# The last value batch of a unit in one piece behind chunk 2 of the next unit, and the copy of the value bank behind exponential 5

## The diff under test

Behind tile 5 stand both halves of the last value batch of the unit before, and none behind tile 7. ScalarE copies the value bank behind exponential 5 instead of 7. Everything else keeps its place.

```diff
--- before.py
+++ after.py
@@ -38,6 +38,7 @@
 BATCH = 4
 NBATCH = KT // BATCH
 PV_AT = 1
+LAST_AT = 5
 LATE = 2
 PBUFS = 16
 STBUFS = 3
@@ -533,8 +534,11 @@
                         b, half = j // BATCH - LATE, j // 2 % 2
                         if b >= 0 and exp:
                             pv_batch(s, t, b, half)
-                        if b < 0 and prev:
+                        if b < 0 and prev and j < LAST_AT:
                             pv_batch(s - 1, 1 - t, NBATCH + b, half)
+                        if j == LAST_AT and prev:
+                            pv_batch(s - 1, 1 - t, NBATCH - 1, 0)
+                            pv_batch(s - 1, 1 - t, NBATCH - 1, 1)
 
             step(-1, 0, exp=False, prev=False, aux_max=False, aux_sum=False)
 
@@ -698,7 +702,7 @@
                     wait(act, st_full, item_base(s) + item + 1)
                     wait(act, pv_done, NBATCH * s + j // BATCH + 1 - PBUFS // BATCH)
                     nc.scalar.activation(probs[:, j % PBUFS, :], st[:, (1 + item) % STBUFS, :], ACT.Exp, scale=0.25).then_inc(st_taken, 1)
-                    if j == BATCH + PV_AT + 2 and prev:
+                    if j == LAST_AT and prev:
                         copy_pv(s)
 
             aux(-1, 1, 0, 0, True, False)
```

## What the kernel has to compute

```python
x0 = x                                     # (1, 4096, 256) float32
xn = _layernorm(x0)
# attention: 16 heads of 16 columns, 4096 queries and keys
qkv = (xn @ Wqkv + bqkv).reshape(b, s, 16, 48)
scores = einsum('bqhd,bkhd->bhqk', q, k) / sqrt(16)
attn = softmax(scores, axis=-1)
o = einsum('bhqk,bkhd->bqhd', attn, v).reshape(b, s, 256)
# experts: 8, each 256 -> 1024 -> 256 with an exact gelu; argmax routes a token to one of them
ffn = one_hot(argmax(xn @ wr + br)) . (gelu(xn @ w1 + b1) @ w2 + b2)
return x0 + (o @ Wout + bout) + ffn
```

## Baseline

| | before |
|---|---|
| median of 3 runs | 3111.61 us (3110.38 to 3116.57) |
| the profiled execution | 3109.28 us, span 3107.4 us |
| TensorE matmuls (PE) | 2964.5 us busy, 95% |
| VectorE (DVE) | 2504.2 us, 81%; reduction of a chunk (L828) x2048, 1214 ns, 172.4 us idle ahead of it |
| ScalarE (ACT) | 2436.4 us, 78%; exponential (L700) x4096, 596 ns |
| GpSimd (POOL) | 428.1 us, 14% |
| value matmuls (L512) | x16384, 66.4 us idle ahead of them, 46.2 of it released by GpSimd's `v_unit` (L961) |
| granted TensorE clock | 0.988 of full speed over the span |

### One profiled run, no edit

The page is one execution under the profiler, slowest core; times in us unless marked ns, Lnnn a source line. Parts: engine busy times, 40 slices in busy tenths (PEclk is TensorE's granted clock), DMA queues, the critical chain, the costliest instruction groups (busy, mean ns, idle before and its releaser), DMA issues. The chain is left out here.

```text
span 3107.4 us, 99055 instructions
## 1 busy us (share of the span) xinstructions
PE 2964.5 (95%) x27826; PEld 1262.1 (41%) x27826; DVE 2504.2 (81%) x2663; ACT 2436.4 (78%) x4786; POOL 428.1 (14%) x1275
## 2 busy tenths in 40 slices
PE   6989999999999999999999999999999999989998
PEld 3423333333333333333333333333333333378887
DVE  5699999999999999999999999999999999321111
ACT  5268898898988998888898898988888898822221
POOL 0001111111111111111111100011111111013231
PEclk9889999999999999999999999999999999999999
DMA  6212222222222222222221111111112122135553
GB/s 195 74 30 46 46 46 46 46 46 46 45 45 41 43 43 46 46 46 46 46 46 46 45 45 41 43 43 46 46 46 46 46 46 46 70 114 212 210 205 128
DMA packets 90445, 204.62 MB, mean 66 GB/s; under 512 B 30881, under 2 KB 68007, under 8 KB 72231
## 3 DMA queue, kind: packets, MB, share of 16 engines
q1 hardware_dynamic: 83498, 187.89, 24.7%
q0 software_dynamic: 6912, 16.28, 1.5%
HBM read 182.59 MB, written 22.85 MB: 66 GB/s over the span
## 5 line engine op out<-in xcount | busy, mean ns | idle before, releaser
L828 DVE TENSOR_REDUCE chunk_max<-ring 128x1 f32<-128x1024 f32 x2048 | 2364.8, 1214 | 172.4 <-PE ring L480 166.1
L700 ACT ACTIVATE big<-st 128x512 f32<-128x512 f32 x4096 | 2190.6, 596 | 159.3 <-PE st L471 101.3
L512 PE MATMUL pv<-big,v_unit 128*32 128x256 f32 x16384 | 1310.1, 391 | 66.4 <-POOL v_unit L961 46.2
L480 PE MATMUL ring<-keys,queries 48*128 48x512 f16 x4096 | 1256.6, 385 | 13.7 <-DVE chunk_max L828 11.3
L471 PE MATMUL st<-queries,keys 51*128 51x512 f16 x4096 | 1256.7, 382 | 10.6 <-issue 8.5
L471 PEld LDWEIGHTS st<-queries,keys 51*128 51x128 f16 x4096 | 340.7, 93 | 890.3 <-issue 794.6
L512 PEld LDWEIGHTS pv<-big,v_unit 128*32 128x32 f32 x16384 | 326.5, 108 | 705.8 <-issue 692.1
L480 PEld LDWEIGHTS ring<-keys,queries 48*128 48x128 f16 x4096 | 352.2, 93 | 54.8 <-DVE chunk_max L828 42.9
L990 POOL TENSOR_TENSOR wide<-o_sum,inv_sum 128x64 f32 (+1 forms) x128 | 37.5, 293 | 1710.6 <-DVE inv_sum L835 1698.5
L727 ACT ACTIVATE big<-ring,b_sb 128x256 f32<-128x256 f32 x184 | 77.0, 470 | 241.4 <-PE ring L603 241.4
L603 PE MATMUL ring<-big,v_all 128*128 128x256 f32 x736 | 164.7, 382 | 0.8 <-DVE big L919 0.8
(11 more groups left out here) (107 smaller groups left out, 906.2 us busy)
## 6 DMA issues: line engine op xcount, KB each, us to landing
keys<-k_parts SPq DMA_DIRECT2D x256, 256.0 KB
v_all<-w SPq DMA_DIRECT2D x46, 1024.0 KB, 7.1
keys<-k_parts SPq DMA_DIRECT2D x256, 128.0 KB
queries<-q_parts SPq DMA_DIRECT2D x256, 32.0 KB
queries<-max_rows SPq DMA_DIRECT2D x384, 1.0 KB
x_sb<-x SPq DMA_DIRECT2D x4, 1024.0 KB, 9.7
token_rows<-wide SPq DMA_DIRECT2D x4, 1024.0 KB, 4.6
q_parts<-wide SPq DMA_DIRECT2D x32, 128.0 KB
```

The costliest lines, as they stand in the source:

```text
L480: ins = nc.tensor.matmul(ring[:, c % 2, half, :], queries[0:SPLIT_ROWS, t, qt * P:(qt + 1) * P], keys[0:SPLIT_ROWS, t, kc * KCHUNK + half ...
L512: last = nc.tensor.matmul(pv[c:c + VCOL, lo:hi], v_unit[:, t, j, :], probs[:, j % PBUFS, lo:hi], start=(j < 4 and half == 0), stop=(j >= K ...
L700: nc.scalar.activation(probs[:, j % PBUFS, :], st[:, (1 + item) % STBUFS, :], ACT.Exp, scale=0.25).then_inc(st_taken, 1)
L828: nc.vector.tensor_reduce(chunk_max[:, t, c // NKC, c % NKC:c % NKC + 1], ring[:, c % 2, :, :].rearrange("p a b -> p (a b)"), axis=X_AXIS, ...
```

## Expected

The prediction took TensorE to set the pace where the change acts, stalled at each unit's first value batch. Saving 0.15 us in 126 units, 19 us, under the known 3111.61 us gave 3093 us, range 3074 to 3112.

## Timing with the edit

New time over old: 1.0022, so close to no change.

The changed kernel takes 3116.78 us (median of 13 runs, 3112.52 to 3120.97) against 3109.18 us of the kernel before (13 runs, 3105.63 to 3116.57): a ratio of 1.0022, 95% interval 1.0013 to 1.0031. It is slower by 7.6 us; the forecast was 3093 us, 19 us under the 3111.61 us known before. (A unit, in all that follows, is one of the 128 rounds of the attention.)

What follows compares the result with a forecast made beforehand.

Steps and rivals of the forecast that it cites:

- most of the gain would be given back: Exponential 6, behind the earlier copy, ends only near 1527.80 and the scores of tile 9 need its slot; 0.22 us saved.
- the way to the other side: Copy ahead of exponential 6 holds ScalarE; the score slot costs 0.15 us more a unit, then 3130 us; slower 0.11.
- GpSimd would not set the new end: At the value batch behind tile 9: GpSimd's refill done near 1527.67, ahead of the value batch near 1528.07.
- the end of GpSimd's refill: Value table refill: begins 0.41 us behind the last half's end near 1526.65, takes 0.61, done near 1527.67.
- the unit shown: Timeline unit of the kernel before, half behind tile 5 at 1525.37; value batch predicted near 1528.07 instead of 1528.29.
- the stalls of 0.4 and 0.6 us: TensorE at a unit's first value batch: units released by ScalarE stood for 0.4 instead of 0.6 us and save less.
- The sum of the prediction: Saving over the attention's units: 0.15 us in 126 units, 19 us.
- absorb a chunk that comes late: VectorE gets chunk 3 half a microsecond late, but idles ahead of chunk 5 and behind the auxiliary item.

## Afterwards

### Why the prediction was wrong

**The main cause.** The changed kernel took 3116.78 us against 3109.18 before, because the stall of TensorE did not go away but moved to the scores of tile 9, behind a chain through ScalarE that is as long as the old one. The copy starts 0.7 to 0.8 us earlier, but it now stands ahead of exponential 6, and the scores of tile 9 need the slot that exponential 6 empties. Units come in two lengths that alternate, about 19.6 and 20.1 us. From the half batch behind tile 5 to the one behind tile 9 it was 2.82 us before and 2.82 after in the short ones, 2.91 before and 3.01 after in the long ones. Three variants of the changed kernel show the chain. With the copy put behind exponential 6 instead of 5 it took 3109.25 us, the time of before; with a copy of half the width (which leaves the output of half of the queries stale) 3090.13 us, the 0.21 us that the copy got shorter in every unit; with TensorE's waits between the scores of tile 9 and the value batch moved ahead of those scores 3098.67 us.

**What was right.** The prediction named this chain: both halves of the value batch (the double batch), copy, exponential 6, scores of tile 9, value batch. It said that most of the gain would be given back in it. It also named it as the way to the other side, with a chance of 0.11, and priced that at 0.15 us a unit; the units got 0.04 us longer in the mean. That GpSimd would not set the new end held as well. It put the end of GpSimd's refill 2.30 us behind the start of the batch, and it was 2.31 (1534.24 to 1536.55), but that was luck: the refill did not start behind the batch but behind GpSimd's own work on the maxima, 0.63 us after the batch had ended.

**The step that failed.** It is the length of the chain. The prediction gave it 2.70 us and so a saving of 0.22 us in the unit shown and 0.15 us in the mean. In a long unit of the changed kernel it is 3.00 us:

| link | predicted | measured, long unit |
|---|---|---|
| start of the double batch to the copy | 1.28 | 1.23 |
| start of the copy to exponential 6 | 0.60 | 0.49 |
| exponential 6 to the scores of tile 9 | 0.55 | 0.74 |
| scores of tile 9 to the value batch | 0.27 | 0.54 |

The last link is the worst. It was taken as half the distance of a pair of scores in an undisturbed stretch; even there the half batch started 0.31 us behind the scores ahead of it (1526.17 and 1526.48 in the kernel before):

```profile
1526.17 0.38 PE L471 MATMUL st<-queries,keys 51*128 51x512 f16 x1
```

In the new place, four semaphore waits stand in TensorE's queue between the two, as three instructions, each with an increment of a counter. They start 0.15 us apart (at 1536.74, 1536.89 and, with a register instruction of 0.09 us between, 1537.14), and behind a stall they are no longer hidden:

```profile
L70 PEldq EVENT_SEMAPHORE  x3: 51/51/51, 1536.7 to 1537.1; - x3
```

With them moved ahead of the scores the link was 0.32 us in all units, so they cost 0.22 us in a long unit and 0.13 in a short one, where the register instruction is not there. The third link was taken as the distance between two exponentials that follow one another; a matmul that waits for an exponential needs its whole duration (596 ns) and 0.14 us more. Both errors have one root: distances were read where everything is queued up, and used where an engine starts from a standstill.

The page Perfetto Trace Analysis of the Trainium skill, in its section on sequencer-only instructions, says that the wait and the spread of a semaphore update are not inside the time that a profile reports. The trace agrees as far as it goes: each satisfied wait is reported with 51 ns, and the next one starts 0.15 us behind it.

**Why the change gives nothing even so.** It shortens one leg and lengthens another. Two halves in a row end 0.7 us earlier than two with a pair of scores between, but the scores of tiles 6 and 7 come behind them. With the value batch moved alone and the copy left behind exponential 7, units got 0.43 us longer than before; with the copy moved alone they got 0.78 us longer. The two belong together, and together they come out even.

**The releaser that was read wrong.** The waits of the kernel before put 14.9 of 21.0 us down to GpSimd's refill of the value table. The table is double, and the refill in a unit is for the next one. With the refill done twice (in one unit from 1536.67 to 1538.05 us, 0.77 us longer), the changed kernel took 3117.68 us, within the noise of the 3116.78 without. All of the old stall was that of ScalarE's copy: in the trace of the kernel before, TensorE's wait for the copy takes 404 to 573 ns in 120 of 121 units and the one for the refill 51 ns in each. So the stalls of 0.4 and 0.6 us, which the prediction put down to two engines, are both the copy's. The sum of the prediction did not hang on it, since it let ScalarE end the new stall. The same page, under dependency chains, advises to look at the semaphores that an instruction waits for; here that would have shown it before any run.

**VectorE.** It was said to absorb a chunk that comes late, and nothing speaks against it: its waits for chunks were 52.3 us in 40 units before and 45.1 after, and the short units are no longer than before. Its reductions do hold up the plain scores of tile 8, but that wait is over before the one for exponential 6.

**What stays open.** The units account for about 5 of the 7.6 us between the medians. The profiled execution began its first plain scores 3.8 us later, where the two kernels do not differ, and whether such a shift is part of the 7.6 us is not settled by these runs. The 0.1 us that the long units lost lies between the double batch and the copy (1.23 us against 1.14 in the short ones), where the trace has ScalarE's wait as an instruction of its own in the long units; before, the copy came behind exponential 7, and the wait cost nothing. That is read from the traces, and no run took this instruction out.

### What to carry to other kernels

When a producer of a stall is moved forward on its own engine, the instructions that it passes are delayed, and with few slots their consumer stalls instead: write the new chain out to the next matmul before counting a gain. Read its links where an engine restarts from a wait, not where it runs with a full queue, and count the waits between two instructions as work once they stand behind a stall. Satisfied waits put ahead of the stall cost less: that alone made this kernel 0.6% faster than the changed one, and 0.4% faster than the one before. And check a named releaser against the index that the wait uses, and against how long the engine's wait for it took.

### What the runs showed of the hardware

- Four satisfied semaphore waits in three instructions on TensorE start 0.15 us apart and cost 0.22 us behind a stall where a register instruction stands among them (0.54 against 0.32 us from one matmul to the next), 0.13 us where none does. Where nothing stalls they seem to be hidden: the value batches in an undisturbed stretch stand 1.11 us apart with waits of the same kind between them.
- Sixteen value matmuls in a row took 1.00 us to the next scores (1534.24 to 1535.24), two groups of eight 0.57 us each: the second group follows with 0.43 us.
- With the value batch moved alone, the granted clock fell from 1.00 to 0.50 (1.2 GHz) for the last 58 us of the attention, where TensorE had done the same work with gaps 0.4 us longer in every unit than in the kernel before; three of four executions were about 18 us longer for it. Longer gaps alone do not explain it: with the copy moved alone they were 0.8 us longer, and the clock stayed at 1.00 in the same stretch of the profiled execution.
